# A graph network kernel: the first chunk of its attention layer is prepared inside the stage before, and the end waits behind the other paths

## What was changed

The tensors and the five value steps of the mild path are declared ahead of the feature stage. During that stage, once the scores of the first rounds are there, VectorE copies the first five tiles' scores, TensorE transposes them, SyncE stores them to `first_dram` and broadcasts the first `AROW` from there; ScalarE makes their exponentials; VectorE makes the first three of the five value steps between its copies of scores. The last two steps stand behind the decision and ahead of the branch. The constants `JB`, `JT`, `NES` and `UP` are made in the feature stage too. At the end, the wait for the stores (`kept_out`) stands behind the branches of the other paths.

```diff
...
+    def products(dve, w, g):
+        tiles = slice(g * GROUPS, (g + 1) * GROUPS)
+        if not w and not g:
+            dve.wait_ge(first_factors, 2)
+        elif not w and g == 1:
+            dve.wait_ge(factors, 4)
+        if w or g:
+            dve.wait_ge(valued, w * GROUPS + g)
...
+            sp.wait_ge(first_rows, 1)
+            sp.dma_start(first_dram[:, :].rearrange("h (t q) -> (h t) q", q=P), FR[:, :]).then_inc(first_rows, 16)
+            sp.wait_ge(first_rows, 17)
+            for h in range(HEADS):
+                sp.dma_start(AROW[:, 0, h, :], first_dram[h, :].partition_broadcast(P)).then_inc(mild_rowed[0], 16)
             for i in range(4):
                 sp.wait_ge(rowed, 1 + i)
...
+                for j in range(LEVELS):
+                    nc.vector.memset(JB[:, j:j + 1], 896.0 + 768.0 * (-LOWEST / RUNG - RUNGS * j))
+                    ins = nc.vector.memset(JT[:, :, j], 6.0 * RUNGS * j)
+                step(ins)
+
+                def first_copies():
+                    dve.wait_ge(scored, 3)
+                    nc.vector.tensor_scalar(EL[:, 0, 0:GROUPS, :].rearrange("p t h -> p h t"), ES[:, 0, 0, :, 0:GROUPS], 768.0 / RUNG, None, ALU.mult)
+                    nc.vector.tensor_copy(FS[:, :, :], ES[:, 0, 1, :, 0:GROUPS]).then_inc(first_scores, 1)
...
+                    if g == 4:
+                        first_copies()
+                    if g == 6:
+                        dve.wait_ge(first_scores, 2)
+                        nc.vector.tensor_copy(FR[:, :], PA[0:HEADS * GROUPS, QUADS - 1, 0:P]).then_inc(first_rows, 1)
+                    if m.fast and 6 <= g <= 8:
+                        (products, high_part, lower_part)[g - 6](dve, 0, 0)
...
+                nc.vector.tensor_scalar(NES[:, :, :], ES[:, :, 0, HEADS - 1, :], -1.0, None, ALU.mult).then_inc(lifting, 1)
+                nc.vector.tensor_scalar(UP[:, :, :, :], ES[:, :, 0, :, :], LIFT, None, ALU.mult).then_inc(lifting, 1)
...
                 nc.vector.tensor_scalar(path[:, NOT_MILD:NOT_MILD + 1], within[:, 0:1], -1.0, 1.0, ALU.mult, ALU.add).then_inc(decided, 1)
+                if m.fast:
+                    middle_part(dve, 0, 0)
+                    last_part(dve, 0, 0)
...
+                if g == QUADS - 2:
+                    act.wait_ge(first_scores, 1)
+                    for i, slope in enumerate((1.0, SLOPE)):
+                        nc.scalar.activation(QS[:, 0, i, 0:GROUPS, :].rearrange("p t h -> p h t"), ES[:, 0, 0, :, 0:GROUPS], ACT.Exp, scale=slope).then_inc(first_factors, 1)
...
+                if g == QUADS - 2:
+                    pe.wait_ge(first_scores, 1)
+                    nc.tensor.transpose(PA[0:HEADS * GROUPS, QUADS - 1, 0:P], FS[:, :, :].rearrange("p h t -> p (h t)"), ident[:, :]).then_inc(first_scores, 1)
...
-                scores(0)
...
-                sp.wait_ge(kept_out, 16 * (NCHUNK + 1))
...
-                products(0, 0)
-                high_part(0, 0)
-                lower_part(0, 0)
-                middle_part(0, 0)
-                last_part(0, 0)
+                dve.wait_ge(lifting, 2)
                 lift_last(0, 0)
...
             on_path(sp, NOT_MILD, store_all)
+            sp.wait_ge(kept_out, 16 * (NCHUNK + 1))
```

More of the change, by code:

```diff
@@ L846, in program @@
     rows = sb(top, "rows", [P, 4, P])
+    FS = sb(top, "FS", [P, HEADS, GROUPS])
+    FR = sb(top, "FR", [HEADS * GROUPS, P])
+    first_dram = dram("first_dram", [HEADS, CHUNK])
+    mild_room = ExitStack()
+    MILD_SLOTS = 5
+    SIDE = HEADS * CH1
+    LEVELS, RUNGS, RUNG = 8, 40, 0.45
+    LOWEST = -72.0
+    LADDER = HEADS * LEVELS
+    ROW = 3 * SIDE + LADDER
+    CHUNKS = 2 * NCHUNK
+    TOTAL = CHUNKS * NT
+    LIFT = 2.0 ** 64
+    STORE_AT = 18
+    HELD = 8
+    AROW = sb(mild_room, "AROW", [P, 2, HEADS, CHUNK])
@@ new lines, in program @@
+    MA = sb(mild_room, "MA", [P, MILD_SLOTS, HEADS, CHUNK], F16)
+    AC = sb(mild_room, "fAC", [P, MILD_SLOTS, CHUNK], F16)
+    V = sb(mild_room, "V", [P, GROUPS, 2 * SIDE])
+    VAL = [sb(mild_room, "VAL0", [P, HELD * GROUPS, 2 * SIDE + LADDER], BF16),
+           sb(mild_room, "VAL1", [P, HELD * GROUPS, 2 * SIDE], BF16), sb(mild_room, "VAL2", [P, HELD * GROUPS, 2 * SIDE], BF16)]
+    F = sb(mild_room, "F", [P, 2, GROUPS, ROW])
+    UP = sb(mild_room, "UP", [P, 2, HEADS, NT])
+    NES = sb(mild_room, "NES", [P, 2, NT])
@@ new lines, in program @@
+    QS = sb(mild_room, "QS", [P, 2, 2, NT, HEADS])
+    JB = sb(mild_room, "JB", [P, LEVELS])
+    EL = sb(mild_room, "EL", [P, 2, NT, HEADS])
+    JT = sb(mild_room, "JT", [P, HEADS, LEVELS])
+    LQ = sb(mild_room, "LQ", [P, 2, GROUPS * HEADS, LEVELS])
+    LT = sb(mild_room, "LT", [P, 2, GROUPS, HEADS * LEVELS])
+    TOP = sb(mild_room, "TOP", [P, GROUPS, HEADS])
+    Z1 = sb(mild_room, "fZ1", [P, HEADS, GROUPS])
+    Z2 = sb(mild_room, "fZ2", [P, HEADS, GROUPS])
+    EX = sb(mild_room, "EX", [P, 3, HEADS, GROUPS])
@@ new lines, in program @@
+    PX = sb(mild_room, "fPX", [P, 3, HEADS, GROUPS])
+    T3 = sb(mild_room, "fT3", [P, GROUPS, HEADS, CH1])
+    U3 = sb(mild_room, "fU3", [P, GROUPS, HEADS, CH1])
+    RC = sb(mild_room, "fRC", [P, GROUPS, HEADS])
+    KZ = sb(mild_room, "fKZ", [P, P], F16)
+    mild_room.close()
+    mild_rowed = [sem(f"f_rows{i}") for i in range(2)]
+    first_factors, first_scores, first_rows, lifting = (sem(f"f_{k}") for k in ("first_factors", "first_scores", "first_rows", "lifting"))
+    zeros, factors, product, high, lower, middle, valued, ladder, sd, lifted, compared, masked, exponents, powers = either[0:14]
@@ new lines, in program, with held, sides @@
+    weighed, staged, finished = (sem(f"f_{k}") for k in ("weighed", "staged", "finished"))
+    def held(w, g):
+        r = (w * GROUPS + g) % HELD
+        return slice(r * GROUPS, (r + 1) * GROUPS)
+    def sides(part, w, g):
+        return VAL[part][:, held(w, g), 0:2 * SIDE]
+    def products(dve, w, g):
[6 more added lines that the diff above has]
+            dve.wait_ge(valued, w * GROUPS + g)
+        for i in range(2):
+            ins = nc.vector.tensor_tensor(V[:, :, i * SIDE:(i + 1) * SIDE].rearrange("p t (h c) -> p t h c", c=CH1), GE[:, w, tiles, :, :],
+                                          QS[:, w, i, tiles, :].unsqueeze(3).to_broadcast([P, GROUPS, HEADS, CH1]), ALU.mult)
+        ins.then_inc(product, 1)
@@ new lines, in high_part, with middle_part, lower_part @@
+    def high_part(dve, w, g):
+        dve.wait_ge(product, w * GROUPS + g + 1)
+        if w * GROUPS + g >= HELD:
+            dve.wait_ge(weighed, (NCHUNK - 1) * NT + (w * GROUPS + g - HELD + 1) * GROUPS)
+        nc.vector.tensor_copy(sides(0, w, g), V[:, :, :]).then_inc(high, 1)
+    def middle_part(dve, w, g):
+        dve.wait_ge(lower, w * GROUPS + g + 1)
+        nc.vector.tensor_copy(sides(1, w, g), V[:, :, :]).then_inc(middle, 1)
+    def lower_part(dve, w, g):
+        dve.wait_ge(high, w * GROUPS + g + 1)
+        nc.vector.tensor_tensor(V[:, :, :], V[:, :, :], sides(0, w, g), ALU.subtract).then_inc(lower, 1)
@@ new lines, in last_part @@
+    def last_part(dve, w, g):
+        rungs = Chain(dve, ladder)
+        rungs.n = (w * GROUPS + g) * 2
+        tiles = slice(g * GROUPS, (g + 1) * GROUPS)
+        scores = EL[:, w, tiles, :].rearrange("p t h -> p (t h)")
+        rungs(nc.vector.tensor_tensor(LQ[:, 0, :, :], scores.unsqueeze(2).to_broadcast([P, GROUPS * HEADS, LEVELS]), outer(JB[:, :], GROUPS * HEADS), ALU.add))
+        rungs(nc.vector.scalar_tensor_tensor(out=LQ[:, 1, :, :], in0=LQ[:, 0, :, :], scalar=896.0, in1=LQ[:, 0, :, :], op0=ALU.is_ge, op1=ALU.mult))
+        flat = LQ[:, 1, :, :].rearrange("p (t h) j -> p t (h j)", h=HEADS)
+        nc.vector.scalar_tensor_tensor(out=VAL[0][:, held(w, g), 2 * SIDE:2 * SIDE + LADDER].bitcast(I16), in0=flat,
+                                       scalar=896.0 + 768.0 * RUNGS, in1=flat, op0=ALU.is_lt, op1=ALU.mult)
+        dve.wait_ge(middle, w * GROUPS + g + 1)
+        nc.vector.tensor_tensor(sides(2, w, g), V[:, :, :], sides(1, w, g), ALU.subtract).then_inc(valued, 1)
@@ L859, in program, with store_tiles @@
     decided, kept_out = sem("decided"), sem("kept_out")
+    def store_tiles(sp, c):
+        lo, up = c * GROUPS, (c + 1) * GROUPS
+        full = min(up, NT - 1)
+        sp.dma_start(out[lo * P:full * P, :].rearrange("(t p) d -> p t d", p=P), X[:, lo:full, :]).then_inc(kept_out, 16)
+        if up == NT:
+            sp.dma_start(out[(NT - 1) * P:N, :], X[0:N - (NT - 1) * P, NT - 1, :]).then_inc(kept_out, 16)
     whole = ExitStack()
@@ L1367, in program @@
         ROUNDS = NT // SLOTS
[L1368 to L1401, removed]
         PN = pb(inner_ctx, "fPN", [P, 8, BANK])
@@ L1405, in program @@
         loaded = [sem(f"f_loaded{i}") for i in range(SLOTS)]
[L1406 to L1416, removed]
+        rowed = mild_rowed
         def value_steps(n, k):
@@ L1436, in store @@
                     sp.wait_ge(finished, n + 1)
[L1437 to L1441, removed]
```

(29 more changed lines are left out.)

## What the kernel has to compute

```python
def _gat_conv(x, W, a_src, a_dst, b, src, dst):       # 4 heads of 32 channels
    h = (x @ W).reshape(n, H, C_OUT)
    e_src = jnp.sum(h * a_src[None], -1)
    e_dst = jnp.sum(h * a_dst[None], -1)
    e = jax.nn.leaky_relu(e_src[src] + e_dst[dst], SLOPE)
    m = jax.ops.segment_max(e, dst, num_segments=n)
    ex = jnp.exp(e - m[dst])
    denom = jax.ops.segment_sum(ex, dst, num_segments=n)
    att = ex / denom[dst]
    msg = h[src] * att[:, :, None]
    out = jax.ops.segment_sum(msg, dst, num_segments=n)
    return out.reshape(n, H * C_OUT) + b
...
h = jnp.maximum(_layernorm(x, axis=-1), 0.0)
x = x + 0.5 * out_fwd + 0.5 * out_bwd     # both directions, with self loops
```

## Baseline

| | us |
|---|---|
| median of 3 runs | 1632.86 |
| lowest, highest run | 1631.37, 1636.50 |
| profiled execution, its own time | 1638.21 |
| its span in the trace | 1636.3 |
| busy: TensorE, VectorE, ScalarE | 1365.3, 1170.2, 912.7 |
| chain that ended last: TensorE, VectorE, DMA, issue | 51%, 17%, 5%, 4% |

### Its profile

One profiled execution on the slowest core, in us unless ns is written; L12 is line 12 of the kernel. 1 busy time (PEld: TensorE's weight loads), 2 busy tenths in 40 slices (PEclk: granted clock), 3 DMA queues, 4 the chain that ended last, 5 costly groups with the idle time before them and its releaser, 6 DMA issues.

```text
span 1636.3 us, 61707 instructions
## 1 busy us (share of the span) xinstructions
PE 1365.3 (83%) x28394; PEld 1294.1 (79%) x28394; DVE 1170.2 (72%) x1660; ACT 912.7 (56%) x1597; POOL 23.9 (1%) x35
## 2 busy tenths in 40 slices
PE   3667778399897775889955899999999999999993
PEld 1456677299896764779944899999999999999993
DVE  7999999433224564661066999898989978779783
ACT  1679888211212112220036677878878787888881
POOL 4100000000000000000000000000000000000000
PEclk9878877699998997899977999999999999999997
DMA  2478778667576995467813132323233232323220
GB/s 84 142 232 275 250 242 272 213 221 248 193 247 238 338 333 198 160 204 247 298 42 98 56 88 60 96 60 96 60 92 95 60 95 68 92 69 101 62 71 16
DMA packets 159704, 249.87 MB, mean 153 GB/s; under 512 B 15224, under 2 KB 130421, under 8 KB 159426
## 3 DMA queue, kind: packets, MB, share of 16 engines
q1 hardware_dynamic: 159010, 244.87, 45.6%
q0 software_dynamic: 416, 0.85, 0.2%
HBM read 182.04 MB, written 63.65 MB: 150 GB/s over the span
## 4 chain that ended last, share of the span: by engine, by line
PE 51%; DVE 17%; DMA 5%; issue 4%; ACT 2%; SPq 0%; DVEq 0%; ACTq 0%
PE fPN L1677 19%; PE PA L1335 18%; PE fPN L1681 10%; DMA AB<-adj_ds_f 3%; PE PZ L1289 3%; DVE MA L1573 3%; DVE MA L1564 2%; DMA fAC<-adj_sd_f 1%; PE PA L1357 1%; DVE AB L1091 1%; PE PZ L1278 1%; DVE VAL L1556 1%; ACT MA L1495 1%; DVE WH L1079 1%; DVE H L1041 1%
## 5 line engine op out<-in xcount | busy, mean ns | idle before, releaser
L1677 PE MATMUL fPN<-VAL,MA 128*128 128x66 bf16 x15000 | 668.9, 196 | 18.8 <-DVE MA L1573 17.1
L1495 ACT ACTIVATE MA<-AROW,UP 128x640 bf16<-128x640 f32 x750 | 563.6, 822 | 135.0 <-PE fPN L1681 127.5
L1677 PEld LDWEIGHTS fPN<-VAL,MA 128*128 128x128 f16 x15000 | 578.1, 99 | 23.1 <-DVE MA L1573 15.9
L1681 PE MATMUL fPN<-VAL,fAC 128*128 128x132 bf16 (+1 forms) x3750 | 439.5, 226 | 0.7 <-issue 0.7
L1335 PEld LDWEIGHTS PA<-HL,AB 128*128 128x128 f16 x6250 | 370.4, 100 | 40.7 <-issue 30.3
L1335 PE MATMUL PA<-HL,AB 128*128 128x128 f16 x6250 | 381.8, 223 | 22.5 <-DVE AB L1091 21.4
L1573 DVE TENSOR_TENSOR MA<-MA,fAC 128x2560 f16<-128x2560 bf16 x250 | 370.9, 1484 | 28.6 <-DMA fAC<-adj_sd_f 10.6
L1681 PEld LDWEIGHTS fPN<-VAL,fAC 128*128 128x128 f16 x3750 | 252.0, 99 | 0.8 <-issue 0.8
L620 ACT ACTIVATE SG<-PW 128x400 f16<-128x400 f32 x400 | 171.2, 593 | 35.1 <-PE PW L527 35.0
L1564 DVE TENSOR_SCALAR MA<-AROW,NES 128x640 bf16<-128x640 f32 x250 | 136.8, 547 | 49.1 <-PE fPN L1681 48.8
L394 DVE TENSOR_TENSOR OH<-iota_l,KL 128x2048 f16<-128x2048 f16 x100 | 121.4, 1214 | 6.8 <-PE PW L527 5.5
(11 more groups left out here) (231 smaller groups left out, 814.8 us busy)
## 6 DMA issues: line engine op xcount, KB each, us to landing
AB<-adj_sd_f SPq DMA_DIRECT2D x100, 800.0 KB, 4.5
adj_ds_f<-SDS SPq DMA_DIRECT2D x25, 800.0 KB, 7.6
AB<-adj_ds_f SPq DMA_DIRECT2D x25, 800.0 KB, 8.1
AB<-adj_t_f SPq DMA_DIRECT2D x25, 800.0 KB, 4.5
fAC<-adj_sd_f SPq DMA_DIRECT2D x125, 160.0 KB, 2.2
fAC<-adj_ds_f SPq DMA_DIRECT2D x125, 160.0 KB, 2.2
adj_sd_f<-SG SPq DMA_DIRECT2D x12, 1600.0 KB, 7.6
adj_t_f<-SG SPq DMA_DIRECT2D x12, 1600.0 KB, 13.4
```

Source lines behind the costliest of these rows:

```text
L1495: ins = nc.scalar.activation(MA[:, k % SLOTS, h, :].bitcast(BF16), AROW[:, n % 2, h, :], ACT.Relu, bias=UP[:, w, h, k:k + 1], scale=LIFT)
L1677: nc.tensor.matmul(PN[:, bank, h * 2 * CH1:(h + 1) * 2 * CH1].rearrange("p (i n) -> p i n", i=2), MA[:, slot, h, here], pair, start=False, ...
L1681: ins = nc.tensor.matmul(PN[:, bank, 2 * SIDE:2 * SIDE + wide], AC[:, slot, here], VAL[part][:, at, SIDE:SIDE + wide], start=False, stop=F ...
```

## Measured

The kernel needs nearly the same time, 0.41% less.

The changed kernel takes 1627.26 us in the median of 12 runs, the kernel before 1633.12 us in 12 runs beside it. The ratio is 0.9959 with a 95% interval of 0.9949 to 0.9969, so the change is faster by 0.41%, 6.7 us (5.1 to 8.3); the two medians by themselves lie 5.9 us apart.

What follows compares the result with a forecast made beforehand. VectorE was taken to bound the handover; its net gain of 4.1 us plus 2.3 us in the tail made 6.4 us, 0.4%, hence 1626.5 us. No range; the unlikely other side was 1633 or 1635 us, a gain of 3 to 4 us likelier.

Steps and rivals of the forecast that it cites:

- The handover: Decision on the path to first attention mask: about 7 us in place of 13.4, a gain of 6.4 us before the price.
- partly beneath the last step: Between decision and first mask: the 3.6 us branch partly overlaps the last value step, leaving about 7 us in all.
- VectorE the bound: Between decision and first mask: VectorE's work sets the 13.4 us, with the score row's broadcast beside it.
- The price in the feature stage: Before the decision: moved work partly fits idle time but holds back copies; decision 2.3 us later, by estimate.
- a delay by ScalarE's exponentials: Feature stage: exponentials sit between feature copies; counted within the estimated 2.3 us, no size of its own.
- The tail: Last store's issue to the end, 12.5 us: landing hidden with the wait behind the branches, a gain of 2.3 us.
- The strongest way to the other side: Feature stage delayed about 7 us, VectorE's branches end the tail: 1633 us, or 1635 with a slower branch; called unlikely.

## Looking back

### Why the prediction was right

The main cause of the measured 6.7 us (5.1 to 8.3): the stretch between the decision on the path and the first mask of the attention shrank from 13.4 to 6.4 us, of which the decision, now later, gives 2.3 us back at the same clock; and the end no longer waits 3.0 us for the last store before it passes the branches, which is worth 2.6 us. The sum of the traces, 4.7 + 2.6 = 7.3 us, lies within the interval of the measured gain. The forecast was 4.1 + 2.3 = 6.4 us: both stretches and their causes were right, and each term was somewhat too small.

**The handover, forecast as 6.4 us less, is 7.0 us less.** Before, it was 3.6 us of branch, 0.9 us of constants, 4.8 us of the first three value steps and 4.1 us of the other two and the compares. After, it is two value steps (3.2 us from the decision to the end of the last one), 1.9 us of branch that shows, and 1.3 us of small work up to the mask. The prediction let the branch run "partly beneath the last step" and allowed some 0.7 us for it; the idle time ahead of the first instruction behind the branch fell by 1.7 us, from 3.61 to 1.87. The trace, which also holds the branch instructions that the printed views leave out, shows why: VectorE's branch at the end of the feature stage is recorded at 871.58 us, before the last step starts (871.81), and the load of `path` that follows it at 874.42 us, while the last step ran until 873.34 us. Before the change the same two stand at 872.60 and 875.74 us with only the last writes of `path` between them.

**Two chains bounded the handover, and they ended within 0.5 us of each other.** Before, VectorE's steps and compares ran until 885.97 us, and ScalarE, released by the score row at 883.27 us, ended its three lifts for the first mask at 885.54 us. The first line is from the chain of waits, the second from ScalarE's timeline cut at 885 us:

```profile
885.42 0.55 DVE MA L1564 x2
...
883.27 2.27 ACT L1495 ACTIVATE MA<-AROW,UP 128x640 bf16<-128x640 f32 x3 [7.33 <-DMA AROW<-rows_dram]
```

The prediction called VectorE the bound and named the broadcast beside it; it took both out, so its sum did not suffer from that. With the early steps kept and only the broadcast put back behind the decision, the mask came 58.5 us after the stage's first sum, against 57.6 before and 52.1 with the change, and the kernel took 1.0007 (0.9989 to 1.0025) of the time before: nothing was left of the gain. With the broadcast kept early and the three steps put behind the decision (ScalarE's later exponentials then left out the five tiles it had), the mask came at 55.1 us and the kernel took 0.9975 (0.9964 to 0.9987). The early broadcast is what makes the early steps count. The early broadcast with all of VectorE's work left as it was before was not run.

**The price in the feature stage, forecast as 2.3 us, is 2.3 us at the same clock, and that it fits so well is luck.** The forecast was an estimate without a working, and it counted a delay by ScalarE's exponentials that did not come. The decision falls 1.5 us later than before in the trace of the change, but there TensorE was at its higher clock sooner. In the run with the broadcast put back, whose feature stage has the same work on VectorE, ScalarE and TensorE, and whose second quad of matmuls ran at the lower clock as it did before (3.92 us, against 4.02 us before), the decision stands at 46.5 us against 44.2 us: 2.3 us. Of this, 1.7 us are the three steps (45.7 us with them, 44.0 us without, both with the sooner clock); the rest, 0.6 us, is small work: the constants set the stage back by 0.4 us at its start, and the two small tensors `NES` and `UP` take 0.3 us right ahead of the decision. The three steps, 4.6 us of VectorE, fit largely into its waits, but the last of them stands right before the last score copy and holds it back: 0.5 us of the 1.7 are there ahead of this step, and 1.2 us come with it. Whether it would cost less in another place was not tried.

**The exponentials cost nothing.** The prediction had counted them as a possible delay. Their table load of 1.28 us and 0.35 us of work end at 860.9 us, and TensorE starts its matmuls of that quad at 861.40 us, 3.24 us behind those of the quad before (858.16), where the two steps before were 3.22 us each. The table load was there before too, behind the decision at 873.74 us; now ScalarE's later exponentials start without one. The Trainium skill's page "ScalarE: Activation LUTs", section "What ACT_TABLE_LOAD costs", puts the load itself at about 1283 ns and states a load for every switch to a different set; the trace agrees, with 1.28 us and one load. The drain of about 1380 ns that the same sentence adds to each switch does not show here: the load starts at 859.23 us, where the features end (859.22), and the exponentials start at 860.53 us.

**The tail, forecast as 2.3 us, is 2.6 us.** SyncE waited 3.0 us for the output to land before; in the changed kernel this wait does not appear. From the last store's issue to the end it took 12.5 us before and 9.9 us after, and with the wait alone put back 12.8 us, while the kernel took 0.9977 (0.9964 to 0.9991) of the time before. The landing had been priced at 2.2 us after a load of 160 KB; this store kept SyncE waiting for 3.0 us. What is left of the tail is branches: SyncE issues nothing more, and no other engine computes. The branch records in the trace show SyncE walking them from 1614.84 to 1624.11 us, 9.3 us, where it took 8.9 us before (1627.17 to 1636.10); that is why 2.6 and not 3.0 us were gained. Two more traces with the changed end took 10.3 and 10.4 us from the last store's issue; over all five traces the gain lies between 2.1 and 2.9 us. In the 9.9 us of the changed kernel the view of DMA by queue (packets, MB, share) shows nine packets of instructions beside the output, as many as before:

```profile
q1 hardware_dynamic: 582, 0.29, 10.3%
q14 instruction: 9, 0.07, 2.5%
```

The Trainium skill's page "Runtime: NRT & Kernel Launch", section "Instruction fetch mechanics", states that a taken branch whose target is not at hand forces a DMA fetch of it before execution goes on. The trace agrees as far as it goes: SyncE has no record for 1.5 us behind its branch at 1618.56 us and for 2.5 us behind that at 1620.67 us, and packets of instructions start at 1618.58, 1620.66 and 1620.83 us. Each took about 0.5 us, so what fills the rest of the two gaps stays open.

**The strongest way to the other side did not come about.** The prediction feared that the moved work delays the feature stage by as much as the handover gains, and that VectorE's branches end the tail in SyncE's place. The delay was 2.3 us against 7.0 us. VectorE was through its branches at 1622.94 us and SyncE at 1624.11 us, so SyncE still ends the tail, with 1.2 us to spare.

### What to carry to other kernels

Where two engines' chains end together ahead of a hand-over, shortening one can give nothing: here the value steps without the early broadcast left the time at 1.0007 of before, and with it they brought the first mask forward by 3.0 us. Work moved into an engine's waits is not free when something that others wait for stands behind it; count what it holds back, which was 1.7 of 4.7 us here. A wait for stores holds back all that stands behind it, so it belongs behind everything that does not need them.

### What was not expected of the hardware

The granted clock after the same idle time differed from one execution to the next. TensorE had been idle for some 14 us ahead of the first quad in every trace. The eight matmuls of the second quad then took 4.02 us before and 3.92 us in the run with the broadcast put back, but 2.4 us, in two halves of 1.2 us, in the other three traces: there they ran at the higher of the clock's two levels. The rows of before, of the run with the broadcast put back, and of the changed kernel:

```profile
851.28 4.02 PE L1357 MATMUL PA<-WX,AB 128*128 128x272 f32 x8 [0.69 <-ACT AB L1261]
...
846.80 3.92 PE L1489 MATMUL PA<-WX,AB 128*128 128x272 f32 x8 [0.69 <-ACT AB L1386]
...
847.12 1.18 PE L1494 MATMUL PA<-WX,AB 128*128 128x272 f32 x4 [0.69 <-ACT AB L1391]
...
849.41 1.19 PE L1494 MATMUL PA<-WX,AB 128*128 128x272 f32 x4 [1.11 <-DVE ES L1252]
```

Mean granted clock of the stretch from the first sum to the decision, in a table of stretches: the stretch and its length in us, busy us and instructions of TensorE, of its weight loads, of VectorE, ScalarE and GpSimd, then the granted clock, the DMA share and GB/s. The kernel before:

```profile
828.69:872.91 44.22, 21.58 (x79) 15.12 (x79) 32.14 (x85) 20.13 (x54) 0.38 (x1) 0.72 0.01 3
```

and the changed kernel:

```profile
824.47:870.18 45.71, 19.93 (x80) 13.81 (x80) 37.15 (x111) 21.62 (x57) 0.38 (x1) 0.81 0.10 33
```

The clock was 0.72 of full speed before and 0.81 after, TensorE's busy time fell from 21.58 to 19.93 us with one more instruction, and the whole feature stage is 0.8 us shorter where the clock rises sooner (decision at 45.7 and 46.5 us from the sum in two runs with the same work there; the 0.8 us are there by the third quad, ahead of the early broadcast, so the broadcast is not their cause). The Trainium skill's page "TensorE: Matmul & The Clock Gate", section "Part 1: The HAM clock gate", says that the same kernel shows different numbers of slow matmuls from run to run; the traces agree. So 0.8 us of the 5.5 us by which this pair of traces differs at the first mask are put down to the clock, and 4.7 us to the change. There is one trace of the kernel before; whether the change makes the sooner rise likelier stays open.
